# Four-layer AdaLN transformer on one core: product and scale of the norms in one VectorE operation a batch, the shift on ScalarE, loops written out

## The chip, the cores and the metric

The kernel runs on one core of one Trainium2 chip. The metric is device time in microseconds of one execution.

## The reference

Four layers, each with an attention-like part and a mixture-of-experts part, on 4096 tokens of 128 features in 16 batches of 256. Ahead of each part stands a layer norm whose result is scaled and shifted with factors of its batch:

```python
h = _layernorm(x, axis=-1) * (1 + ca) + sa
x = x + ga * _L0_attn_ref(h, ...)
h = _layernorm(x, axis=-1) * (1 + cb) + sb
x = x + gb * _L0_ffn_ref(h, ...)
...
def _layernorm(x, axis=-1, eps=1e-05):
    m = jnp.mean(x, axis=axis, keepdims=True)
    v = jnp.var(x, axis=axis, keepdims=True)
    return (x - m) / jnp.sqrt(v + eps)
...
def _rmsnorm(x, w):
    rms = jax.lax.rsqrt(jnp.mean(x * x, axis=-1, keepdims=True) + EPS)
    return w * x * rms
```

The scale (1 + ca) and the shift sa are one column of 128 features for each batch. The last part of layer 3 is itself a small block with two `_rmsnorm`, which have a gain and no shift. So there are ten norms: eight centred, with scale and shift, and two uncentred.

## The kernel before, in words

The program is a row of stages. A stage opens a block with one program for each engine and ends in a barrier of all engines, so no work of the next stage, not even its weight loads, starts ahead of the end of the last. Data lie with the features on the 128 partitions and the tokens on the free axis: xT (the residual stream), hT (a norm's result) and, in the last part, nT are 128 x 4096 f32 in SBUF.

`norm_stage` (line 145) is called ten times: n0a, n0b, n1a, n1b, n2a, n2b, n3a, n3b (centred, xT to hT) and n3c, n3d (uncentred, hT to nT). It works on eight chunks of 512 columns (CH), NCH = 8, with two PSUM buffers for means and two for variances.

The first half makes the logarithm of the variance. For each chunk, TensorE multiplies by a matrix of 1/128 to get the mean on every partition (line 187), VectorE subtracts it (line 225), ScalarE squares (line 206), TensorE takes the mean of the squares (line 181, one chunk behind the mean), and ScalarE takes the logarithm with eps as bias (line 199, one chunk behind the square). An uncentred norm leaves mean and subtraction out. On TensorE and ScalarE the first two chunks are written out and the other six run in a loop of three trips with two chunks each (`chunks`, line 165); on VectorE all eight run in a loop of four trips (line 221). In a loop the addresses and the values that semaphores are compared with come from registers.

The second half makes the result, in four pieces of 1024 columns (PIECES): ScalarE turns the logarithm into 1/sqrt by an exponential with scale -0.5 (line 215), VectorE multiplies the centred data by it (line 240), and then, one piece behind, takes each of a piece's four batches with its own factors: `tensor_scalar` with a multiplication by the scale column and an addition of the shift column (line 233), or the gain alone in an uncentred norm (line 235). These are written out, not looped. The second half's loads of ScalarE's table are one for the logarithm and one for the exponential, in each norm.

Of the kernel before, what the change touches and what calls it, by code (L numbers as in the profile page):

```python
# [6 lines left out]
ALU = mybir.AluOpType  # L7
ACT = mybir.ActivationFunctionType
# [6 lines left out]
P = 128  # L15
NBATCH = 16
SEQ = 256
TOK = NBATCH * SEQ
CH = 512
# [13 lines left out]
def after(b, per, k):  # L33

    return b * per + k
# [109 lines left out]
def norm_stage(nc, name, src, dst, ones_over_d, scale_of, shift_of, centred=True, eps=LN_EPS):  # L145

    with ExitStack() as ctx:  # L149
        st = Stage(nc, ctx, name)  # L150
        PIECES = 4
        sq = [st.sb(f"sq{i}", [P, CH]) for i in range(2)]
        rstd = st.sb("rstd", [P, TOK])
        mean_ps = [st.ps(f"mean{i}", [P, CH]) for i in range(2)]
        var_ps = [st.ps(f"var{i}", [P, CH]) for i in range(2)]
        eps_col = st.sb("eps", [P, 1])
        eps_set, mean_done, centred_done, squared, var_done, logged, inverted, scaled, shifted = (
            st.sem(n) for n in ("eps_set", "mean_done", "centred_done", "squared", "var_done", "logged",
                                "inverted", "scaled", "shifted"))
        block = ctx.enter_context(nc.Block())  # L160

        def chunk(a, c):
            return a[:, bass.ds(c * CH, CH)]

        def chunks(eng, step):
            step(0, 0)
            step(1, 1)
            with eng.Fori(1, NCH // 2) as i:
                step(2 * i, 0)
                step(2 * i + 1, 1)  # L170

        def later(c, n):
            return not isinstance(c, int) or c >= n

        @block.tensor
        def _(pe):
            def variance(c, par):
                pe.wait_ge(squared, after(c, 1, 1))
                if later(c, 2):
                    pe.wait_ge(logged, after(c, 1, -1))  # L180
                pe.matmul(var_ps[par][:, :], ones_over_d[:, :], sq[par][:, :], start=True, stop=True).then_inc(var_done, 1)

            def step(c, par):
                if centred:
                    if later(c, 2):
                        pe.wait_ge(centred_done, after(c, 1, -1))
                    pe.matmul(mean_ps[par][:, :], ones_over_d[:, :], chunk(src, c), start=True, stop=True).then_inc(mean_done, 1)
                if later(c, 1):
                    variance(c - 1, 1 - par)
            chunks(pe, step)  # L190
            variance(NCH - 1, 1)

        @block.scalar
        def _(act):
            act.wait_ge(eps_set, 1)

            def log(c, par):
                act.wait_ge(var_done, after(c, 1, 1))
                act.activation(chunk(rstd, c), var_ps[par][:, :], ACT.Ln, bias=eps_col[:, 0:1]).then_inc(logged, 1)

            def step(c, par):
                if centred:
                    act.wait_ge(centred_done, after(c, 1, 1))
                if later(c, 2):
                    act.wait_ge(var_done, after(c, 1, -1))
                act.activation(sq[par][:, :], chunk(dst if centred else src, c), ACT.Square).then_inc(squared, 1)
                if later(c, 1):
                    log(c - 1, 1 - par)
# [9 lines left out]
        def _(dve):  # L218
            dve.memset(eps_col[:, :], eps).then_inc(eps_set, 1)
            if centred:  # L220
                with dve.Fori(0, NCH // 2) as i:
                    for par in range(2):
                        c = 2 * i + par
                        dve.wait_ge(mean_done, after(c, 1, 1))
                        dve.tensor_tensor(chunk(dst, c), chunk(src, c), mean_ps[par][:, :], ALU.subtract).then_inc(centred_done, 1)
                dve.wait_ge(squared, NCH)

            def shift(k):
                dve.wait_ge(scaled, k + 1)
                for n in range(k * NBATCH // PIECES, (k + 1) * NBATCH // PIECES):  # L230
                    piece = dst[:, n * SEQ:(n + 1) * SEQ]
                    if centred:
# [12 lines left out]


def attention_stage(nc, name, src, w, consts, scratch, finish, band=False, nan_guard=False):
# [2627 lines left out]
```

## Time and profile before

| what | value |
|---|---|
| median of 3 runs | 4687.65 us (4686.12 to 4689.23) |
| the profiled execution | 4690.02 us, span of its trace 4688.2 us |
| busy TensorE, VectorE, ScalarE, GpSimd | 3575.5 us (76%), 2280.8 us (49%), 1788.9 us (38%), 859.1 us (18%) |
| norm n3a, first half | 3025.2 to 3042.6 us of the span |
| norm n3a, second half | 3042.6 to 3054.9 us of the span |

The shares of the whole mix many stages. A norm is one of some thirty stages, and its engines must be read in its own stretch. In a row of the timeline, times count from the start of the span; "x2 2.36" means that two neighbouring instructions of one kind were merged into one row that is 2.36 us long. An instruction's duration holds the way through its engine's pipeline, so that neighbours on one engine overlap: what an instruction costs in a row of its like is the distance between two starts.

### The profile page before, as it was taken

What the parts mean: (1) busy time and instruction counts of PE and PEld (TensorE: products, weight loads), DVE (VectorE), ACT (ScalarE), POOL (GpSimd) and SP (SyncE); (2) the same over time, 40 slices, a digit from 0 to 9 for tenths busy, and PEclk for the clock granted to TensorE, in tenths of its full rate; (3) what the DMA queues carried; (4) which work ended last, traced back from release to release, by engine and by line L of the source; (5) the groups of instructions that cost most, each with busy time, mean ns of one, the idle gap of its engine ahead of it and who ended that gap; (6) DMA issues with size and microseconds to landing.
All of it is one profiled execution on the core that took longest, in us unless ns stands there. A gap on an engine that the chain in (4) does not pass through costs nothing. (4 is left out here: it accounts for less than half of the span.)

```text
span 4688.2 us, 88654 instructions
## 1 busy us (share of the span) xinstructions
PE 3575.5 (76%) x32908; PEld 1966.5 (42%) x32908; DVE 2280.8 (49%) x5182; ACT 1788.9 (38%) x3457; POOL 859.1 (18%) x868
## 2 busy tenths in 40 slices
PE   4997368749993899589999659962988846994398
PEld 2554245425551344245555324331555514552243
DVE  3665452234445233256556323262999935563333
ACT  2444012113331344334334425564777622442043
POOL 1120017411100344222222013200000002110032
PEclk7999579968895899789999869975999968996599
DMA  2220033212210100122222010024000022220100
GB/s 76 59 57 21 6 134 69 28 47 63 53 32 16 30 0 0 25 43 44 43 43 43 1 34 0 0 78 81 1 1 1 1 73 74 55 50 4 35 0 18
DMA packets 203475, 169.24 MB, mean 36 GB/s; under 512 B 93570, under 2 KB 178180, under 8 KB 198564
## 3 DMA queue, kind: packets, MB, share of 16 engines
q1 hardware_dynamic: 191860, 155.27, 13.5%
q0 software_dynamic: 11264, 8.92, 1.4%
q8 instruction: 265, 4.34, 0.4%
q14 instruction: 86, 0.70, 0.1%
HBM read 106.93 MB, written 52.46 MB: 34 GB/s over the span
## 5 line engine op out<-in xcount | busy, mean ns | idle before, releaser
L601 ACT ACTIVATE att_prob<-att_slot 128x768 f32<-128x768 f32 (+1 forms) x384 | 283.9, 740 | 469.5 <-PE att_slot L494 316.6
L707 DVE TENSOR_REDUCE att_neg<-att_slot 128x6 f32<-128x768 f32 (+1 forms) x384 | 329.8, 862 | 244.0 <-PE att_slot L469 147.4
L2465 PE MATMUL e_out_ps<-e_hid,e_down_w 128*128 128x512 f32 x784 | 396.4, 595 | 2.0 <-POOL e_hid L2508 2.0
L1179 DVE TENSOR_REDUCE att_neg<-att_slot 128x6 f32<-128x768 f32 x256 | 244.7, 957 | 227.7 <-PE att_slot L975 224.1
L1100 ACT ACTIVATE att_prob<-att_slot 128x768 f32<-128x768 f32 x256 | 207.6, 811 | 330.9 <-PE att_slot L989 330.8
L2489 ACT ACTIVATE e_weight<-e_wb_ps 128x512 f32<-128x512 f32 x256 | 152.9, 597 | 397.5 <-PE e_wb_ps L2450 377.1
L2453 PE MATMUL e_g_ps<-main_hT,e_gate_w 128*128 (+1 forms) x528 | 272.8, 600 | 0.0
L2508 POOL TENSOR_TENSOR e_hid<-e_act,e_weight 128x512 f32<-128x512 f32 x128 | 163.4, 1277 | 490.7 <-PE e_out_ps L2465 194.5
L2553 DVE TENSOR_TENSOR e_hid<-e_act,e_weight 128x512 f32<-128x512 f32 x128 | 88.6, 692 | 320.6 <-PE e_out_ps L2465 202.1
L2465 PEld LDWEIGHTS e_out_ps<-e_hid,e_down_w 128*128 128x128 f32 x784 | 145.9, 189 | 198.1 <-issue 160.3
L2508 POOL TENSOR_TENSOR e_hid<-e_mid,e_weight 128x512 f32<-128x512 f32 x128 | 162.1, 1266 | 267.3 <-PE e_out_ps L2465 136.8
L2496 ACT ACTIVATE e_act<-e_g_ps 128x512 f32<-128x512 f32 x264 | 157.6, 597 | 131.4 <-PE e_g_ps L2453 130.8
L1642 DVE SCALAR_TENSOR_TENSOR ssm_kept<-ssm_decay_ps,ssm_states 128x256 f32<-128x256 f32 x512 | 194.1, 424 | 9.6 <-PE ssm_decay_ps L1529 8.8
L2537 DVE TENSOR_TENSOR e_mid<-e_act,e_u_ps 128x512 f32<-128x512 f32 x128 | 87.4, 688 | 226.0 <-PE e_u_ps L2456 209.9
L1648 DVE TENSOR_TENSOR ssm_moved<-ssm_kept,ssm_feed_ps 128x256 f32<-128x256 f32 x512 | 191.8, 420 | 1.2 <-PE ssm_feed_ps L1517 1.2
L452 PE MATMUL att_slot<-att_mask_t,att_ident_b 128*128 128x256 bf16 x768 | 152.3, 281 | 43.6 <-DVE att_neg L707 37.8
L374 POOL MEMSET att_v_pad<- 128x1280 f32 (+1 forms) x6 | 8.9, 1520 | 881.6 <-POOLq L149 881.6
L1585 ACT ACTIVATE main_hT<-dt,ssm_a_neg 128x128 f32<-128x128 f32 x512 | 165.4, 496 | 0.6 <-DVE ssm_a_neg L1629 0.6
L1585 ACT ACTIVATE ssm_decay<-dt,ssm_a_neg 128x128 f32<-128x128 f32 x512 | 165.5, 496 | 0.0
L452 PE MATMUL att_slot<-att_mask_s,att_ident_b 128*128 128x256 bf16 x768 | 157.1, 288 | 3.7 <-DMA att_kst<-stack_rows 2.4
L510 PE MATMUL att_o_ps<-att_prob,att_v_pad 128*32 128x64 f32 (+2 forms) x4096 | 157.5, 287 | 0.3
L2450 PE MATMUL e_wb_ps<-e_w_parts,e_pick 96*128 (+1 forms) x256 | 98.9, 386 | 73.1 <-DVE e_w_parts L2526 73.1
(445 smaller groups left out, 7517.6 us busy)
## 6 DMA issues: line engine op xcount, KB each, us to landing
stack_rows<-att_parts SPq DMA_DIRECT2D x192, 96.0 KB, 2.3
att_qst<-stack_rows SPq DMA_DIRECT2D x96, 96.0 KB
att_kst<-stack_rows SPq DMA_DIRECT2D x96, 96.0 KB
att_qst<-stack_rows SPq DMA_DIRECT2D x96, 64.0 KB
att_kst<-stack_rows SPq DMA_DIRECT2D x96, 64.0 KB
e_gate_w<-in_m_gate_w SPq DMA_DIRECT2D x6, 1024.0 KB, 5.0
e_down_w<-in_m_down_w SPq DMA_DIRECT2D x6, 1024.0 KB, 10.3
diff_q<-att_parts SPq DMA_DIRECT2D x64, 96.0 KB, 2.1
```

Of the source, the lines that this page charges most:

```text
L452: pe.matmul(out, ident_b[:, :], mask[:, :], start=True, stop=False)
L601: act.activation(prob[(k // 2) % 2][:, 2 * (k % 2):2 * (k % 2) + 2, :], x[:, :, 0:SW], ACT.Exp, scale=SCALE).then_inc(sem("exped"), 1)
L707: dve.tensor_reduce(neg[:, 2 * k:2 * k + 2, :], x, AX.X, ALU.max, negate=True).then_inc(sem("maxed"), 1)
L1100: act.activation(prob[(k // 2) % 2][:, 2 * (k % 2):2 * (k % 2) + 2, :], slot_of("t", k)[:, :, 0:SW], ACT.Exp, scale=SCALE).then_inc(sem("e ...
L1179: dve.tensor_reduce(neg[:, :, k, :], x, AX.X, ALU.max, negate=True).then_inc(sem("maxed"), 1)
L1585: e = act.activation(out, of, ACT.Exp, scale=a_neg[:, hf, n:n + 1])
L1642: dve.scalar_tensor_tensor(out=kept[:, g, :], in0=decay_ps[t % 2][:, g, :], scalar=DECAY_MIN, in1=states[:, (t - 1) % W, g, :], op0=ALU.ma ...
L1648: dve.tensor_tensor(moved[:, g, :], kept[:, g, :], feed_ps[t % 4][:, g, :], ALU.add).then_inc(sem("add_done"), 1)
L2453: pe.matmul(g_ps[i % 2][:, :], gate_w[:, i, :], x, start=True, stop=True).then_inc(sem("gate_done"), 1)
L2465: pe.matmul(out_ps[:, :], down_w[:, i, :], hid[i % RING][:, :], start=(i == 0 and not bias), stop=(i == NB - 1)).then_inc(sem("down_done"), 1)
L2496: act.activation(dst, g_ps[i % 2][:, :], function).then_inc(sem("acted"), 1)
L2508: pool.tensor_tensor(hid[i % RING][:, :], mid[i % RING][:, :], weight[blocks[i] % 2][:, :], ALU.mult).then_inc(sem("weighed"), 1)
```

## The change

All ten norms change. In the first half the loops are written out, so that every address and every semaphore value is a constant; the order of the operations on each engine is the same. In the second half the four pieces of 1024 columns become eight chunks of 512. VectorE runs one `scalar_tensor_tensor` for each batch of 256 columns: centred data times the scale column times 1/sqrt (line 231 of the changed file). In a centred norm the shift goes to ScalarE as an identity with the shift column as bias, in place, behind the exponential of the chunk after it (line 200). ScalarE, not VectorE, now waits for the last shift of the stage.

```diff
@@ def norm_stage @@
-        PIECES = 4
+        PER = CH // SEQ
...
         def chunk(a, c):
-            return a[:, bass.ds(c * CH, CH)]
...
+            return a[:, c * CH:(c + 1) * CH]
+
+        def batch(a, n):
+            return a[:, n * SEQ:(n + 1) * SEQ]
 
         @block.tensor
...
-            chunks(pe, step)
-            variance(NCH - 1, 1)
+            for c in range(NCH + 1):
+                if centred and c < NCH:
+                    mean(c)
+                if c >= 1:
+                    variance(c - 1)
 
         @block.scalar
...
+            def shift(c):
+                for n in range(PER * c, PER * c + PER):
+                    act.wait_ge(scaled, n + 1)
+                    act.activation(batch(dst, n), batch(dst, n), ACT.Identity, bias=shift_of(n)).then_inc(shifted, 1)
...
-            chunks(act, step)
-            log(NCH - 1, 1)
-
+            for c in range(NCH + 1):
+                if c < NCH:
+                    square(c)
+                if c >= 1:
+                    log(c - 1)
             act.wait_ge(logged, NCH)
-            for k in range(PIECES):
-                piece = rstd[:, k * TOK // PIECES:(k + 1) * TOK // PIECES]
-                act.activation(piece, piece, ACT.Exp, scale=-0.5).then_inc(inverted, 1)
+            for c in range(NCH + 1):
+                if c < NCH:
+                    act.activation(chunk(rstd, c), chunk(rstd, c), ACT.Exp, scale=-0.5).then_inc(inverted, 1)
+                if centred and c >= 1:
+                    shift(c - 1)
+            if centred:
+                act.wait_ge(shifted, NBATCH)
 
         @block.vector
...
+            def scale(c):
+                dve.wait_ge(inverted, c + 1)
+                for k in range(PER):
+                    n = PER * c + k
+                    dve.scalar_tensor_tensor(out=batch(dst, n), in0=batch(dst if centred else src, n), scalar=scale_of(n),
+                                             in1=batch(rstd, n), op0=ALU.mult,
+                                             op1=ALU.mult).then_inc(scaled, 1)
+
             dve.memset(eps_col[:, :], eps).then_inc(eps_set, 1)
             if centred:
-                with dve.Fori(0, NCH // 2) as i:
-                    for par in range(2):
-                        c = 2 * i + par
-                        dve.wait_ge(mean_done, after(c, 1, 1))
-                        dve.tensor_tensor(chunk(dst, c), chunk(src, c), mean_ps[par][:, :], ALU.subtract).then_inc(centred_done, 1)
+                for c in range(NCH):
+                    centre(c)
                 dve.wait_ge(squared, NCH)
-
-            def shift(k):
-                dve.wait_ge(scaled, k + 1)
-                for n in range(k * NBATCH // PIECES, (k + 1) * NBATCH // PIECES):
-                    piece = dst[:, n * SEQ:(n + 1) * SEQ]
-                    if centred:
-                        dve.tensor_scalar(piece, piece, scale_of(n), shift_of(n), ALU.mult, ALU.add).then_inc(shifted, 1)
-                    else:
-                        dve.tensor_scalar(piece, piece, scale_of(n), None, ALU.mult).then_inc(shifted, 1)
-
-            for k in range(PIECES):
-                piece = slice(k * TOK // PIECES, (k + 1) * TOK // PIECES)
-                dve.wait_ge(inverted, k + 1)
-                dve.tensor_tensor(dst[:, piece], (dst if centred else src)[:, piece], rstd[:, piece], ALU.mult).then_inc(scaled, 1)
-                if k >= 1:
-                    shift(k - 1)
-            shift(PIECES - 1)
-            dve.wait_ge(shifted, NBATCH)
+            for c in range(NCH):
+                scale(c)
+            dve.wait_ge(scaled, NBATCH)
```

ScalarE in n0a, second half: before,

```order
L199 ACTIVATE n0a_rstd<-n0a_var,n0a_eps 128x512
L215 ACT_TABLE_LOAD
L215 ACTIVATE n0a_rstd<-n0a_rstd 128x1024 x4
L149 UNCONDITIONAL_BRANCH
L582 UNCONDITIONAL_BRANCH
```

and in the changed kernel (n0a_rstd is first the logarithm, then 1/sqrt; main_hT the result; main_mod holds the scale and shift columns):

```order
L204 ACTIVATE n0a_rstd<-n0a_var,n0a_eps 128x512 x2
L215 ACT_TABLE_LOAD
L215 ACTIVATE n0a_rstd<-n0a_rstd 128x512 x2
L200 ACTIVATE main_hT<-main_hT,main_mod 128x256 x2
L215 ACTIVATE n0a_rstd<-n0a_rstd 128x512
L200 ACTIVATE main_hT<-main_hT,main_mod 128x256 x2
```

The exponentials from the third chunk on now stand behind shifts; there is one table load ahead of them, as before, and none ahead of an identity.

VectorE in n0a, from the centring to the end of the stage: before (the loop's body stands once),

```order
L221 UNCONDITIONAL_BRANCH
L221 ISA
L225 ISA
L225 TENSOR_TENSOR main_hT<-main_xT,n0a_mean 128x512
L224 REGISTER_ALU
L225 ISA
L225 TENSOR_TENSOR main_hT<-main_xT,n0a_mean 128x512
L221 REGISTER_ALU
L221 COMPARE_AND_BRANCH
L240 TENSOR_TENSOR main_hT<-main_hT,n0a_rstd 128x1024 x2
L233 TENSOR_SCALAR main_hT<-main_hT,main_mod 128x256 x4
L240 TENSOR_TENSOR main_hT<-main_hT,n0a_rstd 128x1024
```

and in the changed kernel:

```order
L235 MEMSET n0a_eps 128x1
L225 TENSOR_TENSOR main_hT<-main_xT,n0a_mean 128x512 x8
L231 SCALAR_TENSOR_TENSOR main_hT<-main_hT,main_mod,n0a_rstd 128x256 x16
L151 UNCONDITIONAL_BRANCH
L617 UNCONDITIONAL_BRANCH
```

The register instructions and the branch are gone, and sixteen operations take the place of four products and sixteen scalings.

## Rows read from the trace of the kernel before

**Rows 1.** Busy time by stretch: start:end, us, busy time (instructions) of each engine; n3a.

```profile
core 0: us, PE busy (x) PEld busy (x) DVE busy (x) ACT busy (x) POOL busy (x), PEclk, DMA share, GB/s
3025.20:3042.60 17.40, 15.31 (x32) 5.41 (x32) 5.57 (x9) 11.15 (x17) 0.00 (x0) 1.00 0.00 0
3042.60:3054.90 12.30, 0.00 (x0) 0.00 (x0) 9.80 (x20) 5.19 (x6) 0.00 (x0) 0.62 0.00 0
```

**Rows 2.** Timeline, second half of n3a: start us, us, engine line operation [idle before].

```profile
3043.92 3.90 ACT L215 ACTIVATE n3a_rstd<-n3a_rstd 128x1024 f32<-128x1024 f32 x4
3045.09 2.36 DVE L240 TENSOR_TENSOR main_hT<-main_hT,n3a_rstd 128x1024 f32<-128x1024 f32 x2 [5.13 <-ACT n3a_rstd L215]
3047.36 1.38 DVE L233 TENSOR_SCALAR main_hT<-main_hT,main_mod 128x256 f32<-128x256 f32 x4
...
3052.21 2.67 DVE L233 TENSOR_SCALAR main_hT<-main_hT,main_mod 128x256 f32<-128x256 f32 x8
3055.36 0.33 SPq L1241 DMA_DIRECT2D ssm_in_w_in<-in_s_w_in  x1
```

**Rows 3.** Timeline, first half of n3a.

```profile
3027.98 1.13 PE L181 MATMUL n3a_var<-n3a_sq,main_ones_over_d 128*128 128x512 f32 x2 [0.77 <-ACT n3a_sq L206]
...
3031.69 1.12 PE L181 MATMUL n3a_var<-n3a_sq,main_ones_over_d 128*128 128x512 f32 x2
...
3032.65 1.02 PE L187 MATMUL n3a_mean<-main_xT,main_ones_over_d 128*128 x2
...
3033.83 0.69 DVE L225 TENSOR_TENSOR main_hT<-main_xT,n3a_mean 128x512 f32 x1 [1.31 <-PE n3a_mean L187]
...
3034.72 0.63 ACT L206 ACTIVATE n3a_sq<-main_hT 128x512 f32 x1 [0.87 <-PE n3a_var L181]
3035.26 0.67 ACT L199 ACTIVATE n3a_rstd<-n3a_var,n3a_eps 128x512 f32 x1
...
3035.40 1.12 PE L181 MATMUL n3a_var<-n3a_sq,main_ones_over_d 128*128 128x512 f32 x2
...
3039.11 1.12 PE L181 MATMUL n3a_var<-n3a_sq,main_ones_over_d 128*128 128x512 f32 x2
```

**Rows 4.** Line 187: a mean's passes in n0a, ns min/median/max, first and last start.

```profile
L187 PE MATMUL n0a_mean<-main_xT,main_ones_over_d x16: 592/592/1192, 31.7 to 46.2; 128*128 x12, 128*128 128x512 f32 x4
```

**Rows 5.** Timeline, variances of chunks 0 and 2 of n0a.

```profile
35.35 1.12 PE L181 MATMUL n0a_var<-n0a_sq,main_ones_over_d 128*128 128x512 f32 x2
...
39.38 1.13 PE L181 MATMUL n0a_var<-n0a_sq,main_ones_over_d 128*128 128x512 f32 x2 [0.33 <-ACT n0a_sq L206]
```

**Rows 6.** Lines 225 and 206: their register instructions, ns min/median/max.

```profile
L225 DVEq FUSED_REGOPS  x64: 69/69/82, 33.8 to 3832.6; - x64
...
L206 ACTq FUSED_REGOPS  x60: 46/46/60, 38.3 to 4254.5; - x60
```

**Rows 7.** Timeline, the uncentred norm n3c.

```profile
3858.72 0.69 ACT L199 ACTIVATE n3c_rstd<-n3c_var,n3c_eps 128x512 f32 x1
...
3861.30 0.69 ACT L199 ACTIVATE n3c_rstd<-n3c_var,n3c_eps 128x512 f32 x1
...
3865.72 3.90 ACT L215 ACTIVATE n3c_rstd<-n3c_rstd 128x1024 f32<-128x1024 f32 x4
...
3873.46 2.19 DVE L235 TENSOR_SCALAR nT<-nT,gains 128x256 f32<-128x256 f32 x8
```

**Rows 8.** Timeline, ScalarE elsewhere: with a bias column (lines 1369, 1370), without (line 1352).

```profile
3073.73 0.69 ACT L1369 ACTIVATE ssm_in_absolute<-ssm_in_x_ps,ssm_in_cols 128x512 f32<-128x512 f32 x1 [0.83 <-PE ssm_in_x_ps L1304]
3074.32 0.68 ACT L1370 ACTIVATE ssm_in_relu<-ssm_in_x_ps,ssm_in_cols 128x512 f32<-128x512 f32 x1
...
3122.32 1.15 ACT L1352 ACTIVATE ssm_in_x_in<-ssm_in_conv 128x512 f32<-128x512 f32 x2
```

**Rows 9.** Groups of ScalarE: line 1585, exponentials with a scale column; busy us, mean ns.

```profile
L1585 ACT ACTIVATE ssm_decay<-dt,ssm_a_neg 128x128 f32<-128x128 f32 x512 | 165.5, 496 | 0.0
```

**Rows 10.** Timeline, VectorE: product and sum over 256 columns, written out and looped.

```profile
3023.84 0.88 DVE L2587 SCALAR_TENSOR_TENSOR main_xT<-e_out_ps,main_mod,main_xT 128x256 f32<-128x256 f32 x2 [1.22 <-PE e_out_ps L2465]
...
4672.80 8.21 DVE L1742 SCALAR_TENSOR_TENSOR main_xT<-main_hT,main_mod,main_xT  x16 [0.86 <-DVE main_hT L2659]
```

More of the change, by code:

```diff
@@ L150, in norm_stage @@
         st = Stage(nc, ctx, name)
-        PIECES = 4
+        PER = CH // SEQ
         sq = [st.sb(f"sq{i}", [P, CH]) for i in range(2)]
         rstd = st.sb("rstd", [P, TOK])
+        eps_col = st.sb("eps", [P, 1])
         mean_ps = [st.ps(f"mean{i}", [P, CH]) for i in range(2)]
         var_ps = [st.ps(f"var{i}", [P, CH]) for i in range(2)]
-        eps_col = st.sb("eps", [P, 1])
         eps_set, mean_done, centred_done, squared, var_done, logged, inverted, scaled, shifted = (
-            st.sem(n) for n in ("eps_set", "mean_done", "centred_done", "squared", "var_done", "logged",
-                                "inverted", "scaled", "shifted"))
+            st.sem(n) for n in ("eps_set", "mean_done", "centred_done", "squared", "var_done", "logged", "inverted", "scaled", "shifted"))
@@ L160, in norm_stage @@
         block = ctx.enter_context(nc.Block())
         def chunk(a, c):
-            return a[:, bass.ds(c * CH, CH)]
[L165 to L173, printed above, removed]
+            return a[:, c * CH:(c + 1) * CH]
+        def batch(a, n):
+            return a[:, n * SEQ:(n + 1) * SEQ]
@@ L175, in _ @@
         @block.tensor
         def _(pe):
[L177 to L183, printed above, removed]
-                if centred:
[L185 to L189, printed above, removed]
@@ L190, in _, with variance, mean @@
-            chunks(pe, step)
-            variance(NCH - 1, 1)
+            def variance(c):
+                pe.wait_ge(squared, c + 1)
+                if c >= 2:
+                    pe.wait_ge(logged, c - 1)
+                pe.matmul(var_ps[c % 2][:, :], ones_over_d[:, :], sq[c % 2][:, :], start=True, stop=True).then_inc(var_done, 1)
+            def mean(c):
+                if c >= 2:
+                    pe.wait_ge(centred_done, c - 1)
+                pe.matmul(mean_ps[c % 2][:, :], ones_over_d[:, :], chunk(src, c), start=True, stop=True).then_inc(mean_done, 1)
@@ L193, in _ @@
+            for c in range(NCH + 1):
[3 more added lines that the diff above has]
+                    variance(c - 1)
         @block.scalar
         def _(act):
-            act.wait_ge(eps_set, 1)
[L197 to L208, printed above, removed]
@@ L209, in _, with square @@
-            chunks(act, step)
-            log(NCH - 1, 1)
-            act.wait_ge(logged, NCH)
-            for k in range(PIECES):
-                piece = rstd[:, k * TOK // PIECES:(k + 1) * TOK // PIECES]
-                act.activation(piece, piece, ACT.Exp, scale=-0.5).then_inc(inverted, 1)
+            def square(c):
+                if centred:
+                    act.wait_ge(centred_done, c + 1)
+                if c >= 2:
+                    act.wait_ge(var_done, c - 1)
+                act.activation(sq[c % 2][:, :], chunk(dst if centred else src, c), ACT.Square).then_inc(squared, 1)
@@ new lines, in shift, with log @@
+            def shift(c):
+                for n in range(PER * c, PER * c + PER):
+                    act.wait_ge(scaled, n + 1)
+                    act.activation(batch(dst, n), batch(dst, n), ACT.Identity, bias=shift_of(n)).then_inc(shifted, 1)
+            def log(c):
+                act.wait_ge(var_done, c + 1)
+                act.activation(chunk(rstd, c), var_ps[c % 2][:, :], ACT.Ln, bias=eps_col[:, 0:1]).then_inc(logged, 1)
+            act.wait_ge(eps_set, 1)
+            for c in range(NCH + 1):
[3 more added lines that the diff above has]
+                    log(c - 1)
@@ L217, in _, with centre @@
+            act.wait_ge(logged, NCH)
+            for c in range(NCH + 1):
[3 more added lines that the diff above has]
+                    shift(c - 1)
+            if centred:
+                act.wait_ge(shifted, NBATCH)
         @block.vector
         def _(dve):
+            def centre(c):
+                dve.wait_ge(mean_done, c + 1)
+                dve.tensor_tensor(chunk(dst, c), chunk(src, c), mean_ps[c % 2][:, :], ALU.subtract).then_inc(centred_done, 1)
```

1 line of the change is left out of this document (removed).

## The prediction

> **What bounds the kernel now.** I read the time stage by stage, since every stage ends in a barrier of all engines: a microsecond won inside a norm is a microsecond of the whole, unless the norm's own slowest engine hides it. First I read the busy time of each engine over the two halves of one norm, n3a [rows 1]. In the first half (means, centring, squares, variances, logarithms) TensorE is busy 15.31 of 17.40 us. In the second half (exponentials, then product, scale and shift) TensorE does nothing and VectorE is busy 9.80 of 12.30 us, ScalarE 5.19. The reader is to see two stages with two different limits.
>
> Then I read the second half in order of time [rows 2]. ScalarE's four exponentials run from 3043.92 to 3047.82. VectorE begins at 3045.09 and is never idle again until 3052.21 + 2.67 = 3054.88; SyncE's first transfer of the next stage goes out at 3055.36. So from the first exponential to the end it is 10.96 us: 1.17 of waiting and 9.79 of VectorE. Two neighbours of one kind give VectorE's real price, the distance of their starts: four shifts follow two products of 1024 columns, so a product takes (3047.36 - 3045.09)/2 = 1.135 us, and eight shifts in 2.67 with the last one 0.41 long take 0.323 each. That is 1.135/4 + 0.323 = 0.61 us for a batch of 256 columns, times 16.
>
> Last, the first half in order of time [rows 3]: the variance of an even chunk starts at 3027.98, 3031.69, 3035.40, 3039.11, three rounds of 3.71 us, each one trip of the loop over two chunks. A matrix product is two passes 1.02 - 0.592 = 0.43 us apart [rows 3, 4], 0.86 in all. The round's four products are 3.44; the other 0.27 is loss. The chain that makes it: mean at 3032.65, centring at 3033.83, square at 3034.72, variance at 3035.40, 2.75 us, while TensorE has three products (2.58) to do in that time; and 0.10 between the end of a variance (3031.69 + 0.86) and the next mean.
>
> **Part 1, loops written out, first half.** This removes the register instructions of the loops: on VectorE 0.069 us before each centring, on ScalarE twice 0.046 before a square [rows 6], some 0.16 of the 2.75. The chain becomes about 2.59, TensorE's three products 2.58, and TensorE's own 0.10 goes too. A round is then 3.44 and saves 0.27. In n2a, n3a, n3b three rounds and one register instruction at the loop's entry: 3 x 0.27 + 0.07 = 0.9 us each. In the other five centred norms the first mean passes take up to 1.19 us against a median of 0.59 (the first of the five in [rows 4]), so the first logarithm's table load falls into the first round, which is 39.38 - 35.35 = 4.03 long [rows 5] and waits for ScalarE, not for a register. There I count two rounds and 0.1: 0.64 each. Together 3 x 0.9 + 5 x 0.64 = 5.9 us. Ends: nothing, if other waits take the registers' place; and not much over 6, as TensorE's 0.86 per product stays.
>
> In the two uncentred norms two logarithms two chunks apart start 2.58 us apart [rows 7]; without register work I take 2.42, three rounds, less the slow first passes: 0.4 each, 0.8 in all.
>
> **Part 2, second half of the uncentred norms.** Before: from the first exponential (3865.72) to the last shift (3873.46 + 2.19) 9.93 us [rows 7]. After: VectorE runs sixteen operations of product and scale over 256 columns, and nothing else. Their price is bounded by two rows of the same operation [rows 10]: two neighbours in 0.88 us with the last 0.48 long start 0.40 apart; sixteen of a loop with a register instruction each take 8.21, 0.51 apart. The written-out code has no register instruction, so 0.40. An exponential of 512 columns costs 1.15 - 0.63 = 0.52 (a unary of that size [rows 8]), which is less than two operations of VectorE, so VectorE sets the pace: 0.63 + 0.11 for the first exponential and its signal, 16 x 0.40, 0.08 for the last one's tail: 7.2. Won: 2.7 each, 5.4 in two. The other end, 0.51, wins 0.9 each.
>
> **Part 3, second half of the eight centred norms.** VectorE's share falls to 16 x 0.40 = 6.4, but the shifts go to ScalarE, between the exponentials and in one queue with them. Each shift waits for its product, and the exponentials of chunk 2 to 7 stand behind the shifts. The price of an identity with a column as bias over 256 columns is not in the trace. Lower bound: a unary without a column costs 0.52 for 512; the 1024-column exponentials start (3.90 - 1.04)/3 = 0.95 apart [rows 2], so a column costs 0.84 ns, and 256 columns 0.52 - 0.215 = 0.31. Upper bound: 128 columns with a scale column take 165.5/512 = 0.323 [rows 9], plus 128 x 0.84 ns: 0.43. In between: two activations with a bias column over 512 start 0.59 apart [rows 8], so 0.59 - 0.215 = 0.38; I take 0.39, as this row has the bias column itself.
>
> The schedule: two exponentials go ahead; the first product is ready at 0.63 + 0.11 + 0.48 = 1.22, the first shift starts at 1.32. From there ScalarE never rests: sixteen shifts, six exponentials of 0.52, and 0.16 of tail and small waits. The end is 1.32 + 6 x 0.52 + 0.16 + 16 x p = 4.6 + 16p. With p = 0.39 it is 10.84, against 10.96. Won: 0.12 each, 1.0 in eight. With 0.43 it costs 0.5 each, 4.2 in all; with 0.31 ScalarE begins to wait for VectorE, the end is about 9.9, and 8.5 are won.
>
> [...] By the rows a batch cost 0.61 on VectorE; now ScalarE pays half an exponential and a shift, 0.26 + 0.39 = 0.65, so nothing is won per batch, and the 0.12 comes from the earlier start alone. [...]
>
> No other engine's order changes, and the number of table loads stays at two a norm: the listing of the order shows no load before the identities. The barriers pass each gain on.
>
> **Sum.** 5.9 + 0.8 + 5.4 + 1.0 = 13.1 us. The profiled execution took 4690.0 us, 2.4 more than the median of the runs, 4687.65; against it the sum gives 4676.9, against the median 4674.5, which I predict.
>
> **Rivals.**
> (a) The identity costs 0.43, ScalarE's queue grows longer than VectorE's was: 13.1 - 5.2 = 7.9 won, 4679.8. For it: the only row with so few columns and a column operand. Against it: that operand is a scale and its input is read in a stride.
> (b) The registers were not what held the first half; another wait takes their place. Only 6.4 won: 4681.3. For it: the chain of 2.59 and TensorE's 2.58 are so close that any 0.1 of signalling undoes part of it.
> (c) The identity costs 0.31, a bias column adds nothing to the distance of two starts: 13.1 - 1.0 + 8.5 = 20.6 won, 4667. Against it: the 0.59 of [rows 8] with a column, 0.52 without.
> (d) Slower. A shift that waits for a semaphore does not overlap with the operation ahead of it, so each takes its whole 0.50 (0.63 - 0.215 + 0.09 for the column) and 0.10 of signal: p = 0.60. The second half becomes 4.6 + 9.6 = 14.2, 3.24 longer, 25.9 in eight, less the 12.1 of the other parts: 4701.5. The point from which it decides is p = (10.96 + 12.1/8 - 4.6)/16 = 0.49: from there the whole is slower. For it: every identity waits for VectorE's next count, and on VectorE a register instruction ahead of each operation undid the overlap [rows 10]. Against it: in the loop a logarithm that has a wait of its own starts at 3035.26, 0.54 behind a square that is 0.63 long [rows 3].
> (e) The identities could bring table loads of their own; the order, with none ahead of them, excludes it.
>
> **How the numbers follow.** Forecast (gain between 9.5 and 16.5) 0.58; (c) 0.10; (a) 0.13; (b) 0.12; (d) 0.07. Within 0.2% (9.4 us, about what a measurement of this kernel can tell from no change) lie (a) and (b): same 0.25. Faster 0.58 + 0.10 = 0.68, slower 0.07. The range goes from 4666 (just past (c)) to 4683 (past (a) and (b), and the dearer product of part 2, 13.1 - 3.5 = 9.6 won); only (d) and combinations of bad ends stay out.
>
> **What would show it.** In the changed profile: rounds of variances 3.44 apart instead of 3.71 in n3a; product and scale 0.40 apart in n3c and the last of them 7.2 after the first exponential; in n3a identities 0.39 apart, ScalarE without a gap from the first shift on, and the last identity's end 10.8 after the first exponential. Wrong would be: gaps on ScalarE before identities (d), rounds still 3.7 (b), or stages outside the norms that change by more than 2 us, which nothing here foresees.

## The result, and the profile after

| | before | changed |
|---|---|---|
| median of 6 runs each | 4688.66 us (4686.12 to 4691.88) | 4661.56 us (4657.35 to 4665.86) |
| ratio, 95% interval | | 0.9943, 0.993 to 0.9956 |
| profiled execution, span | 4690.02 us, 4688.2 us | 4657.35 us, 4655.5 us |

The kernel became 27.1 us faster, where 13.1 were forecast: the side was right, but the time lies 4.4 us below the range (4666 to 4683). The profile says where the gain came from. First the norms, whose lines are now L175 (variance), L180 (mean), L195 (square), L200 (identity with the shift), L204 (logarithm), L215 (exponential), L225 (centring) and L231 (product and scale).

Busy time by stretch for the two halves of n3a in the changed kernel, columns as in [rows 1]: TensorE still fills the first half (14.51 of 16.50 us), and in the second half ScalarE (12.08) has taken VectorE's place (6.96 instead of 9.80).

```profile
3002.40:3018.90 16.50, 14.51 (x32) 5.46 (x32) 5.57 (x9) 11.11 (x17) 0.00 (x0) 1.00 0.00 1
3018.90:3031.60 12.70, 0.00 (x0) 0.00 (x0) 6.96 (x16) 12.08 (x26) 0.00 (x0) 0.52 0.00 0
```

The first half of n3a in order of time, answering to [rows 3]. The variances of the even chunks start at 3005.09, 3008.62, 3012.06, 3015.49. The first round, with the table load in it, is 3.53, the next two are 3.43, where 3.71 were; 3.44 was forecast. The chain (mean, centring, square, variance) no longer stops TensorE.

```profile
3005.09 1.13 PE L175 MATMUL n3a_var<-n3a_sq,main_ones_over_d 128*128 128x512 f32 x2 [0.64 <-ACT n3a_sq L195]
...
3008.62 1.02 PE L175 MATMUL n3a_var<-n3a_sq,main_ones_over_d 128*128 128x512 f32 x2
...
3012.06 1.02 PE L175 MATMUL n3a_var<-n3a_sq,main_ones_over_d 128*128 128x512 f32 x2
...
3015.49 1.02 PE L175 MATMUL n3a_var<-n3a_sq,main_ones_over_d 128*128 128x512 f32 x2
```

The second half of n3a, answering to [rows 2]. The first exponential starts at 3020.26, the last identity ends at 3029.43 + 1.69 = 3031.12: 10.86 us, forecast 10.84, before 10.96. One chunk takes 1.32 us on ScalarE (exponentials at 3024.96 and 3026.28), and VectorE waits 0.43 or 0.44 us in each for ScalarE's exponential.

```profile
3020.26 1.15 ACT L215 ACTIVATE n3a_rstd<-n3a_rstd 128x512 f32<-128x512 f32 x2
...
3024.96 0.61 ACT L215 ACTIVATE n3a_rstd<-n3a_rstd 128x512 f32<-128x512 f32 x1
3025.48 0.89 ACT L200 ACTIVATE main_hT<-main_hT,main_mod 128x256 f32<-128x256 f32 x2
3025.61 0.88 DVE L231 SCALAR_TENSOR_TENSOR main_hT<-main_hT,main_mod,n3a_rstd 128x256 f32<-128x256 f32 x2 [0.44 <-ACT n3a_rstd L215]
3026.28 0.61 ACT L215 ACTIVATE n3a_rstd<-n3a_rstd 128x512 f32<-128x512 f32 x1
...
3029.43 1.69 ACT L200 ACTIVATE main_hT<-main_hT,main_mod 128x256 f32<-128x256 f32 x4
...
3031.55 0.33 SPq L1239 DMA_DIRECT2D ssm_in_w_in<-in_s_w_in  x1
```

The second half of the uncentred n3c, answering to [rows 7]: sixteen operations in 6.42 us, so 0.40 apart, the last one ending 3840.86 + 6.42 - 3840.19 = 7.09 us after the first exponential (forecast 7.2, before 9.93).

```profile
3840.19 4.27 ACT L215 ACTIVATE n3c_rstd<-n3c_rstd 128x512 f32<-128x512 f32 x8
3840.86 6.42 DVE L231 SCALAR_TENSOR_TENSOR nT<-main_hT,gains,n3c_rstd 128x256 f32<-128x256 f32 x16 [14.53 <-ACT n3c_rstd L215]
```

Summed over ten norms, from the setting of eps to the exponential's table load (first half) and from there to the next stage's first transfer (second half):

| us | before | changed | won | forecast |
|---|---|---|---|---|
| ten first halves | 172.0 | 165.9 | 6.1 | 5.9 + 0.8 |
| ten second halves | 125.2 | 118.4 | 6.8 | 5.4 + 1.0 |

The norms gave 12.8 us. The profiled executions differ by 32.7 in span (the changed one is the fastest of its six), and almost all of the rest lies in two stages that the diff does not touch: att0, from 370.8 to 367.5, and above all att1, the attention of layer 1, from 396.3 to 381.6. No other stage moved by more than 1.3.

In att1, TensorE runs a loop of three trips with four batches each. Its timeline at the first branch back of the kernel before ("issue" is time in which TensorE waited for nothing that the profile shows):

```profile
1166.75 1.22 PE L440 MATMUL att_slot<-att_hb,att_wq 128*128 128x256 f32 x2 [2.92 <-issue]
1167.76 0.63 PE L444 MATMUL att_slot<-att_hb,att_wk 128*128 128x256 f32 x1
1169.78 0.58 PE L444 MATMUL att_slot<-att_hb,att_wk 128*128 128x256 f32 x1 [1.39 <-issue]
```

The same in the changed kernel:

```profile
1158.25 0.69 PE L438 MATMUL att_slot<-att_hb,att_wq 128*128 128x256 f32 x2 [2.54 <-issue]
1158.78 0.70 PE L442 MATMUL att_slot<-att_hb,att_wk 128*128 128x256 f32 x2
1159.27 0.64 PE L450 MATMUL att_slot<-att_mask_s,att_ident_b 128*128 128x256 bf16 x2
```

Both stop for some 2.5 to 3 us at the branch. The kernel before stops a second time, 1.39 us, between the two passes of one matrix product, which read the same two tiles; at its second branch back the two stops are 3.61 and 2.65 us, the second again between the same two passes:

```profile
1259.60 0.69 PE L440 MATMUL att_slot<-att_hb,att_wq 128*128 128x256 f32 x2 [3.61 <-issue]
...
1263.15 0.59 PE L444 MATMUL att_slot<-att_hb,att_wk 128*128 128x256 f32 x1 [2.65 <-issue]
```

In the changed kernel the second stops are gone at both. The granted clock follows. Stretches of 10 us from the end of the trip on, columns as in [rows 1] (the third number from the end is the granted clock); the kernel before:

```profile
1163.80:1173.80 10.00, 5.69 (x49) 3.04 (x48) 2.25 (x5) 1.04 (x2) 0.00 (x0) 0.50 0.16 44
1173.80:1183.80 10.00, 10.00 (x202) 5.51 (x204) 5.35 (x8) 4.03 (x7) 2.65 (x3) 0.77 0.01 2
1183.80:1193.80 10.00, 10.00 (x125) 6.28 (x120) 3.03 (x10) 2.58 (x7) 0.00 (x0) 0.75 0.38 100
```

and the changed kernel:

```profile
1155.70:1165.70 10.00, 6.99 (x107) 3.76 (x106) 5.04 (x8) 2.74 (x5) 0.15 (x1) 0.83 0.13 36
1165.70:1175.70 10.00, 10.00 (x206) 5.87 (x204) 4.33 (x11) 3.51 (x6) 2.64 (x3) 1.00 0.17 41
1175.70:1185.70 10.00, 9.38 (x172) 5.41 (x173) 6.09 (x10) 3.69 (x9) 0.65 (x1) 1.00 0.28 82
```

After two stops the granted clock is 0.50 in the stretch with the stops and 0.77 and 0.75 in the next two, in which TensorE is busy throughout; after one stop it is 0.83 in the first stretch and 1.00 in the second and third. This is one branch of each kernel; all of them are compared below.

**Theory A** supposes that TensorE's instructions are brought in blocks, that the stop at the branch back (2.92 and 2.54 us in the rows above) is a wait for the block of its target, and that the second stop (1.39) comes where the code left in that block runs out before the next block is there; the clock is then low for longer. Writing the norms' loops out puts instructions ahead of att1, 28 more in each centred norm by a count of the listing (8 more float32 products of 4 instructions, as the sixteen of n3a's first half are the 32 matmuls and 32 weight loads of its row above, less 4 others), 84 in the three norms ahead of it, and so would move the border between two blocks away from the loop's head. **Theory B:** the extra gain belongs to the new second half. **Theory C:** it comes from the earlier start of the stage.

### The profile page after: what moved, and what is told of

It reads as the page before. It is cut to its first block and busy times, and to the rows that moved or that the text cites. A ratio compares the mean times of both kernels' runs of the same rounds, so it can differ in the third digit from the quotient of the medians.

```text
span 4655.5 us, 88182 instructions
## 1 busy us (share of the span) xinstructions
PE 3555.2 (76%) x32908; PEld 1959.1 (42%) x32908; DVE 2253.1 (48%) x5142; ACT 1844.7 (40%) x3625; POOL 859.4 (18%) x868
## 3 DMA queue, kind: packets, MB, share of 16 engines
q8 instruction: 262, 4.29, 0.4%
## 5 line engine op out<-in xcount | busy, mean ns | idle before, releaser
L2463 PE MATMUL e_out_ps<-e_hid,e_down_w 128*128 128x512 f32 x784 | 396.3, 595 | 2.0 <-POOL e_hid L2506 2.0
L1527 PE MATMUL ssm_decay_ps<-main_ident,main_hT 128*128 128x128 f32 x512 | 89.6, 302 | 88.2 <-ACT main_hT L1583 59.4
```

Source lines behind the costliest of these rows:

```text
L2463: pe.matmul(out_ps[:, :], down_w[:, i, :], hid[i % RING][:, :], start=(i == 0 and not bias), stop=(i == NB - 1)).then_inc(sem("down_done"), 1)
```

## The experiments

In these runs the time of att1 is taken like the stages above, from the first transfer after n1a to the setting of eps in n1b.

**e1: the loops alone.** The first half as in the changed kernel, the second half as before:

```diff
+            for k in range(PIECES):
+                piece = rstd[:, k * TOK // PIECES:(k + 1) * TOK // PIECES]
+                act.activation(piece, piece, ACT.Exp, scale=-0.5).then_inc(inverted, 1)
...
+                        dve.tensor_scalar(piece, piece, scale_of(n), shift_of(n), ALU.mult, ALU.add).then_inc(shifted, 1)
```

> Only the first half is changed (loops written out on all three engines); the second half is the old one (four whole pieces, scale and shift in one operation of VectorE a batch). Outside the norms TensorE's code stands where it stands in the changed kernel. Theory A (what TensorE loses at the trip boundaries of the attention loop depends on where its code stands, so the extra gain belongs to the loops written out): the norms give back about 6 us, stage att1 takes 380 to 385 us as in the changed kernel (before: 396.3), its second stalls of 1.39 and 2.65 us at the trip boundaries are gone, and the kernel takes about 4667 to 4671 us. Theory B (the extra gain comes from the new second half, by what it leaves on ScalarE or by the earlier start it gives): att1 stays near 396 us, and the kernel takes about 4682 us.

Measured: 4672.02 us, ratio 0.9968 (0.9953 to 0.9982) to 4686.61. The norms won 5.5, att1 took 389.2 and had only the two stops at the branches (2.28 and 2.53). This speaks for A, but att1 is longer than the 380 to 385 that A had asked for.

**e2: the second half alone.** The loops and TensorE's program as before:

```diff
+                for k in range(PER):
+                    n = PER * c + k
+                    dve.scalar_tensor_tensor(out=batch(dst, n), in0=batch(dst if centred else src, n), scalar=scale_of(n),
+                                             in1=batch(rstd, n), op0=ALU.mult, op1=ALU.mult).then_inc(scaled, 1)
```

> Only the second half is changed (eight Exps, product and scale in one operation, shift on ScalarE); the loops of the first half stay, and with them TensorE's code as before. Theory A (position of TensorE's code): the norms give back about 6.7 us (2 x 2.82 + 8 x 0.14), att1 stays at about 396 us with its second stalls, and the kernel takes about 4682 us. Theory B (the second half brings the extra gain): att1 takes about 382 us, and the kernel takes about 4668 us.

Measured: 4685.28 us, ratio 0.9993 (0.9984 to 1.0003), so between 7.5 won and 1.4 lost. The second halves won the 6.8, the first halves took 1.4 more in the profiled execution, att1 took 395.4, with second stops of 2.06 and 1.53 between the same two passes as before. This speaks against B. (The profiled execution, 4672.96, is the fastest of ten; what else it won lies spread over stages that the edit does not touch.) By the medians e1 and e2 won 14.6 and 1.3 us, together 15.9 where the whole change won 27.1; the intervals, 8.4 to 22.0 and -1.4 to 7.5, are wide enough for that, but the sum of the two halves is not shown by these medians.

**e3: the kernel before, with 84 instructions more ahead of att1.** 168 waits for squares that are already done, behind n1a's last product (its start: 992.02), where TensorE has nothing else to do. In the trace they are 84 instructions of 51 ns each, two waits in each:

```profile
L194 PEldq EVENT_SEMAPHORE  x84: 51/51/51, 992.0 to 1001.0; - x84
```

The edit:

```diff
+            if name == "n1a":
+                for _ in range(168):
+                    pe.wait_ge(squared, NCH)
```

> The kernel before, with 84 more instructions of TensorE (waits that are long fulfilled, two to an instruction) at the end of the norm n1a, where TensorE has nothing to do for some 11 us: 3 norms with 28 instructions more each stand ahead of att1's loop in the changed kernel. Theory A (position of TensorE's code): att1 alone takes 10 to 15 us less (about 382 us), without second stalls, and the kernel takes about 4674 us. Theory B or C (start time of the stage, ScalarE): nothing changes, 4688 us, att1 396 us.

Measured: no second stop in att1, as A says, and 387.5 us, 8.8 less where A had asked for 10 to 15. But the kernel took 4682.28 us, ratio 0.9992 (0.9983 to 1.0002): 4.3 less, not 14. The profile shows a part of the reason: the same 84 instructions also stand ahead of att2, which went from 688.3 to 693.8 (with second stops of 0.83 and 1.09 us that it had not had).

**e4: the changed kernel, with 172 more** (344 waits in the same place, 172 instructions in the trace). The 256 that 84 and 172 make was an assumption when this was planned; e5's trace, in the last section, shows one 16 kB packet of q8 for some 256 instructions of TensorE.

> The changed kernel, with 172 more instructions of TensorE of the same kind at the end of n1a, so that 84 and 172 make 256 and att1's loop stands, against a grid of 256 instructions, where it stood before. Theory A with such a grid: the second stalls are back, att1 takes about 394 to 397 us, and the kernel takes about 4673 to 4676 us. Theory A with another grid: att1 may lie anywhere from 380 to 397 us. Theory B or C: att1 stays at 382 us, and the kernel at 4661 us. [...]

Measured: 4676.14 us, ratio 0.9975 (0.9964 to 0.9987), of which 4.8 are the padding's own, since n1a's second half grew from 12.6 to 17.3. att1 took 398.0, a little more than the 394 to 397 asked for: 256 instructions after the place of before, the second stops are back, 2.46 and 2.01 us. The first branch back:

```profile
1163.60 0.79 PE L441 MATMUL att_slot<-att_hb,att_wq 128*128 128x256 f32 x1 [2.50 <-issue]
1166.85 0.58 PE L441 MATMUL att_slot<-att_hb,att_wq 128*128 128x256 f32 x1 [2.46 <-issue]
```

The border now falls between the passes of the first product: 3 instructions of the loop start ahead of the second stop, where 7 did in the kernel before. That is four apart, so the count of 84 or the grid of 256 is not exact to that much.

**e9 and e10: 150 and 212 instead of 172**, to move the border by a known distance.

> The changed kernel with 150 instead of 172 more instructions of TensorE at the end of n1a. In the padded run with 172 the second stall fell between the two passes of the loop's first matmul (0.79 us after the first instruction, 2.46 and 2.01 us long); in the kernel before, between the passes of its second matmul. Theory A with a border every 256 instructions: 22 instructions fewer ahead move the border 22 instructions later in the loop, some 1.3 to 2.2 us after its first instruction (behind the two matmuls of q and k, in the masks or the first scores, counting 2 instructions for a bfloat16 matmul and 4 for a float32 one), and if what lies behind the border comes 3.0 to 3.3 us after the first instruction, the second stall is 1 to 2 us long. Rival (the stall hangs on these matmuls, not on a border in the code): it stays between the passes of the first or second matmul, or is gone.

Measured: the border moved as far as A says, into the first scores behind the masks, 1.93 us after the first instruction; the second stop was 1.48 us, and 0.90 at the second branch. Ahead of it 25 instructions of the loop start (10 matmuls, 11 weight loads, 4 register instructions and waits), 22 more than the 3 of e4. In these rows each of the two float32 products (L441, L445) is two matmuls, and the four bfloat16 products of the masks (L453) are four. att1 took 398.6. (In this one execution, 4682.73 us, att3 also had a second stop, 1.86 us at its first branch, and took 372.1 instead of 367.2.)

```profile
1163.05 0.69 PE L441 MATMUL att_slot<-att_hb,att_wq 128*128 128x256 f32 x2 [2.61 <-issue]
1163.58 0.59 PE L445 MATMUL att_slot<-att_hb,att_wk 128*128 128x256 f32 x2
1164.01 0.38 PE L453 MATMUL att_slot<-att_mask_s,att_ident_b 128*128 128x256 bf16 x2
1164.23 0.51 PE L453 MATMUL att_slot<-att_mask_t,att_ident_b 128*128 128x256 bf16 x2
1164.67 0.32 PE L464 MATMUL att_slot<-att_kst,att_qst 48*64 48x128 bf16 x2
1166.46 0.42 PE L464 MATMUL att_slot<-att_kst,att_qst 48*64 48x128 bf16 x6 [1.48 <-issue]
```

> The same with 212 more instructions, 40 more than the 172. Theory A with a border every 256 instructions: the loop's first instruction now lies behind the border, with over 200 instructions to the next, which last longer than 3.3 us, so there is no second stall in att1; att1 takes 381 to 391 us. Rival (any padding beyond some length brings the second stall back): second stalls of 2 us as with 172, and att1 395 us or more.

Measured: no second stop in att1, 383.5 us. In the 7.0 us from the loop's first matmul on (1167.93:1174.93) TensorE starts 103 matmuls and 103 weight loads, so 200 instructions do last longer than 3.3 us. att2 behind it took 692.6 and now had second stops of 1.77 and 1.65; the one execution took 4673.47. Together with e4 and e9 this fits a grid of 256 instructions: the stop wanders through the loop's head with the count of instructions ahead of it, and is gone when the border has passed the head.

**e11 and e12: e3's kernel and the changed kernel once more.**

> The kernel before with 84 more instructions once more, for another profile: its ten runs lay between 4672 and 4689 us. Theory A: again no second stall in att1, which takes 381 to 391 us; what else the execution loses or wins lies in the granted clock of other stages. Rival: in some executions the second stall comes back (att1 over 394 us), and that makes the spread.

Measured: att1 382.0 without a second stop, and att2 694.6 with two (1.10 and 2.07). The execution took 4686.48, beside 4684.84 of the kernel before. So e3's missing gain is not a return of att1's stop; att2's loss is a part of it, and the rest is within the spread of the other stages. Over all executions with a loop in att2, it took 690.5 to 694.6 us where it had second stops of 1 us or more (e3, e5, e10, e11) and 685.0 to 689.6 where it had none.

> The changed kernel once more, for the spread of att1 between two executions. Theory A: no second stall in att1; it takes 381 to 391 us (the executions without second stalls so far: 381.6, 389.2, 387.5 and 390.5). If att1 takes 381.6 again to within 0.5 us, its length is a property of the kernel, and the 389.2 and 387.5 of the partial kernels need a cause of their own.

Measured: att1 388.1, no second stop, in an execution of 4669.11. So 381.6 in the first profile was at the good end of a spread: two executions of one code lie 6.5 us apart here, and 5.5 in e3 and e11.

All executions with TensorE's loop (e7 is told of below), by what happens at the branch back:

| second stop in att1 | att1, us | mean |
|---|---|---|
| yes (before, e2, e4, e9) | 396.3, 395.4, 398.0, 398.6 | 397.1 |
| no (changed, e12, e1, e3, e11, e10, e7) | 381.6, 388.1, 389.2, 387.5, 382.0, 383.5, 390.5 | 386.1 |

The groups do not overlap and lie 11.0 us apart in the mean. Up to the loop's first instruction after the first branch back, where no second stop has come yet, they do overlap (155.8 to 159.1 us with, 151.1 to 159.5 without); from there on they take 237.2 to 241.2 us with second stops and 225.7 to 233.5 without, 9.3 apart in the mean. So some 9 us belong to what happens from the first branch on; the other 1.7 arose before any second stop.

The second stops themselves make 2.4 to 4.5 us of it (4.04 before, 3.6 in the mean). The clock behind them makes up for most of the rest. In the 40 us from the loop's first instruction on, at the first and the second branch, the kernel before has a granted clock of 0.77 and 0.87:

```profile
1166.75:1206.75 40.00, 37.99 (x630) 21.52 (x630) 17.97 (x31) 12.09 (x24) 5.44 (x6) 0.77 0.13 35
1259.60:1299.60 40.00, 36.73 (x667) 21.03 (x667) 19.37 (x37) 13.01 (x25) 5.44 (x6) 0.87 0.20 49
```

and the changed kernel 0.94 and 0.89:

```profile
1158.25:1198.25 40.00, 38.91 (x702) 22.59 (x706) 19.83 (x38) 13.80 (x29) 5.58 (x6) 0.94 0.20 54
1242.57:1282.57 40.00, 39.38 (x677) 23.08 (x678) 19.38 (x37) 13.07 (x26) 5.44 (x6) 0.89 0.19 49
```

The mean of the two is 0.82 to 0.84 in the four executions with second stops and 0.88 to 0.94 in the seven without. The difference of the group means, 0.075 of 80 us, is worth 6 us of TensorE's time, by an estimate that takes TensorE as the limit throughout.

**e5 and e6: TensorE's loop written out** in att0, att1 and att3, in the kernel before and in the changed one, so that there is no branch back:

```diff
-            run(pe, step)
+            for s in range(NBATCH + 4):
+                step(s, s % 4)
```

> The kernel before, with TensorE's loop of the three attention stages att0, att1 and att3 written out (the same 20 steps of a batch, no branch back; the other engines keep their loops). Theory A (the branch back leaves TensorE without instructions for some 3 us, where its code stands decides over a second stall, and the lower granted clock behind it costs the rest): no stall over 2 us at the former trip boundaries, the two boundary batches of att1 (29.25 and 28.17 us) come down to 20 to 22, att1 takes 372 to 382 us (396.3 with the loop), att0 and att3 lose at least the 6.7 and 6.6 us of their stalls, and the kernel takes 4640 to 4660 us. Rival (the boundary is slow for another reason, such as the other engines' loops or the scratch transfers): TensorE waits there for something else, att1 stays near 396 us, and the kernel near 4687 us.

> The changed kernel, with the same three loops of TensorE written out. Theory A: att1 takes the same as in the run before this one with the loops written out, within 3 us (the changed kernel's 381.6 comes down by about 10), and the two kernels with the loops written out differ by the norms' own 13 us, not by the 25 us between the kernels with loops; it takes 4630 to 4646 us. Rival (the extra 12 us have another source in the change): the two still differ by about 25 us.

Measured: 4656.02 (ratio 0.9938, 0.9921 to 0.9954) and 4641.56 us (0.9902, 0.9885 to 0.9918), against 4689.24. They differ by 14.5 us: without the branch the change is worth about what the norms give (14.2 in these two profiles, 297.5 against 283.3). No stop over 0.9 us is left in att0 and att1; att0 took 358.4 and 359.2, att3 358.4 twice, 8 to 12 us less than with the loop. att1 took 382.3, just above A's 372 to 382, and 386.2, so 3.9 apart where 3 were asked: it is no shorter than with the loop and without second stops (386.1 in the mean). That the stops at the branch, 5 us in all, left no trace in its length is not explained.

**e7: the second half cut anew.** VectorE multiplies a whole chunk by rstd; of its two batches ScalarE scales and shifts the first, VectorE the second:

```diff
+                act.activation(batch(dst, 2 * c), batch(dst, 2 * c), ACT.Identity, bias=shift_of(2 * c),
+                               scale=scale_of(2 * c)).then_inc(shifted, 1)
...
+                        dve.tensor_tensor(chunk(dst, c), chunk(dst, c), chunk(rstd, c), ALU.mult).then_inc(scaled, 1)
...
+                        dve.tensor_scalar(batch(dst, n), batch(dst, n), scale_of(n), shift_of(n), ALU.mult, ALU.add).then_inc(shifted, 1)
```

> The changed kernel, with the second half of the eight centred norms cut anew: VectorE multiplies a whole 512-column chunk by rstd, then ScalarE takes scale and shift of its first batch in one identity, VectorE those of its second. The theory that ScalarE (0.61 + 2 x 0.35 us a chunk) sets the pace of the second half, and VectorE idles 0.43 us a chunk: each engine has about 1.0 us a chunk, the second half takes about 2 us less in each centred norm (12.6 to 10.6), 16 us in all, and the kernel takes about 4646 us. Rival (the identity waits for VectorE's product, and the hand-over takes what the shorter queue gives): the second half stays at 12.2 to 12.6 us, and the kernel at about 4660 us.

Measured: 4648.56 us, ratio 0.9911 (0.9894 to 0.9927); a second half takes 10.8 instead of 12.6, 14.4 in eight. A chunk now takes 1.01 us on both engines, and neither waits:

```profile
3024.25 0.59 ACT L199 ACTIVATE main_hT<-main_hT,main_mod 128x256 f32<-128x256 f32 x1
3024.38 0.69 DVE L244 TENSOR_TENSOR main_hT<-main_hT,n3a_rstd 128x512 f32<-128x512 f32 x1
3024.74 0.61 ACT L215 ACTIVATE n3a_rstd<-n3a_rstd 128x512 f32<-128x512 f32 x1
3024.99 0.41 DVE L248 TENSOR_SCALAR main_hT<-main_hT,main_mod 128x256 f32<-128x256 f32 x1
3025.26 0.59 ACT L199 ACTIVATE main_hT<-main_hT,main_mod 128x256 f32<-128x256 f32 x1
```

**e8: e7, with the loop written out in all four attention stages**, att2 among them.

> The split of the run before this one and all four attention loops of TensorE written out (att2 too, which waits 4.03 and 3.88 us at its two trip boundaries). If both theories hold the gains add up: about 16 us from the split, 16 to 30 us from att0, att1 and att3, 8 to 16 us from att2, so 4600 to 4622 us. If writing the loops out brings nothing it takes about 4646 us.

Measured: 4613.75 us, ratio 0.9842 (0.9825 to 0.9858): 75 us less than the kernel before and 48 less than the changed one by the medians, the best of the study. att2 went from 689.6 to 673.8; att1, written out once more, took 389.1.

## Why the prediction was half right

- **Part 1 (loops out), 6.7 forecast, 6.1 found.** The rounds are 3.43 instead of 3.44; the first round of n3a, with the table load, gave 0.18 instead of 0.27. Rival (b) fell.
- **Part 2 (uncentred), 5.4 forecast, 5.6 found** (second halves 11.69 and 11.67, now 8.86 each). The operation over 256 columns costs 0.40, as in the first pair of [rows 10].
- **Part 3 (centred), 1.0 forecast, 1.1 found.** The end at 10.86 is that of 4.6 + 16p with p = 0.39, in part by luck: the pair itself gives p = 0.40 (0.89 - 0.49), and the other terms came to 4.46, so two small errors cancel. (a), (c) and (d) fell with it, as identities that wait for a semaphore do overlap (a pair takes 0.89, each 0.49 long). The move by itself won next to nothing: a batch cost 0.61 on VectorE and now costs 0.66 on ScalarE, half of the 1.32 a chunk. e7, with 1.01 a chunk on both, shows the better reading: neither engine should have all of it.
- **The step that failed** is the sum's silent last term, "The barriers pass each gain on", with "stages outside the norms that change by more than 2 us, which nothing here foresees". Barriers pass a gain on only if the next stage takes the same time wherever its code stands. The runs show that att1 does not: some 9 to 11 us in the mean of the executions (14.7 in the two first profiles) hang on whether TensorE stops a second time in the head of its loop, and that moves with the count of instructions ahead of the loop. With the norms' 12.8 that makes 22 to 24 of the 27.1; the other 3 to 5 us are within the spread of executions and not assigned. The terms for the norms were right, 12.8 found for 13.1.

It could have been bounded. The trace of before had the two "issue" stops in att1 (1.39 and 2.65 us, between passes of one product), and the diff adds TensorE instructions ahead of that loop. A line "att1's second stops may go: 4.0 us, and the clock behind them" would have widened the range downwards. That they would go follows from the place of the stop, about 8 instructions into the loop, with 84 more to come, but only for one who takes the reading of theory A for granted, which no run had shown by then.

Theory C was not tried by itself, but the starts of att1 speak against it: 1007.7 us in the kernel before, 1007.8 in e2, 1007.6 in e12, 1008.4 in e11, and from there it takes 396.3, 395.4, 388.1 and 382.0. The spread of att1 among the executions without second stops goes with the clock: over the whole stage the granted clock was 0.86 in those of 381.6, 382.0, 383.5 and 387.5 us and 0.84 in those of 388.1, 389.2 and 390.5, and with the loop written out 0.86 at 382.3 and 0.84 at 386.2 and 389.1. What makes the clock higher in one execution of a code than in another stays open. In att0 a second stop came and went between executions of kernels with the same code up to there (0.92 us before, 1.42 in e11, none in e2 and e3), so its 3.3 us are not claimed for A.

## What to carry to other kernels

An edit that adds or removes TensorE instructions moves all code behind it: look in the trace for "issue" stops at every later loop's head, and give the sum a term of either sign for them. Test such a gain by padding alone, and watch the stages behind, which the padding moves as well (e3 won in att1 and lost in att2). Where a long loop has few trips, writing it out takes the question away for that loop (it moves the code behind it: in e5 att2 had second stops of 1.40 and 1.68 us), and won 33 us (before) and 20 us (changed) here in three stages, by the medians; where two engines share elementwise work, split it so that both have the same time a chunk (1.01 us in e7, where a second half went from 12.6 to 10.8).

## What the runs showed of the hardware

Instructions come as transfers of their own, which the profile lists as DMA queues of kind "instruction". The changed kernel's page has (packets, MB, share):

```profile
q8 instruction: 262, 4.29, 0.4%
q14 instruction: 87, 0.71, 0.1%
```

4.29 MB in 262 packets are 16.4 kB each. For how many instructions one packet stands can be counted where no branch is near: in e5, where TensorE has no loop in att0, from 110 to 400 us of the span. The stretch, with TensorE's matmuls and weight loads, and q8 in it:

```profile
110.00:400.00 290.00, 272.96 (x4477) 166.39 (x4480) 191.31 (x354) 124.21 (x188) 51.22 (x50) 1.00 0.21 57
...
q8 instruction: 35, 0.57, 0.9%
```

8957 instructions to 35 packets are 256 a packet, by one packet more or less at the ends 249 to 263 (its waits, left out here, are 70 more). A border every 256 instructions is also what e4, e9 and e10 fit; by an estimate from these two numbers an instruction takes 64 bytes. That q8 is TensorE's is read from this count and from its times. In the kernel before it has two packets (an answer of the view of transfers for each stretch) around the first branch back, in the stretches 1163.75 to 1164.00 and 1167.25 to 1167.50 us, that is in the first stop and just after the loop's first instruction at 1166.75:

```profile
q8 instruction: 1, 0.02, 23.3%
...
q8 instruction: 1, 0.02, 31.6%
```

So the second block is asked for once the first one runs. It is the same at both branches of all eleven executions with the loop, with and without a second stop: the last packet of q8 ahead of the loop's first instruction starts 2.6 to 3.4 us before it, the next one 0.4 to 1.0 us behind it, and each takes 0.9 to 1.6 us. What differs, by theory A, is whether the code at hand lasts until then. The second stops of e2, e4, e9 and of the kernel before end 2.8 to 3.6 us after the loop's first instruction, wherever the border lies; the stop at the branch itself is 2.3 to 3.6 us in att1. So the traces show the size of a packet, the stop at the branch, and a second stop that moves with the count of instructions ahead of the loop. That TensorE waits for these packets in both stops is theory A's reading of them: the profile itself calls both stops "issue".
